# Order of the first loads and of the output bias in a cross-attention and ternary FFN layer

## What was changed

The block ahead of the branch issues the mask row and the first two slices of wk and ctx. x, in two loads of two tiles each, and the last two slices of wk and ctx are issued behind the branch, ahead of wq. bo moves from behind wo to behind wv, ahead of the gate weights. TensorE takes the third slice of keys ahead of the turns of x, and the fourth between the turns of the first two tiles and those of the last two.

```diff
--- before.py
+++ after.py
@@ -570,7 +570,7 @@
         self.pS, self.pE = c["banks"][0:QT, 0:4, 0:2 * WIN], c["banks"][0:CH, 0:4, :]
         self.pN = bank[6].bitcast(BF16)[:, 0:B * SQ]
         self.pO = bank[4:6]
-        self.x_loaded = [sem(f"x_loaded{j}") for j in range(TILES)]
+        self.x_loaded = [sem(f"x_loaded{b}") for b in range(B)]
         self.wk_loaded, self.ctx_loaded = ([sem(f"{n}{k}") for k in range(KC)] for n in ("wk_loaded", "ctx_loaded"))
         self.row_loaded, self.counted, self.flagged, self.constant = sem("row_loaded"), sem("counted"), sem("flagged"), sem("constant")
         self.wq_loaded, self.wv_loaded, self.mask_loaded = sem("wq_loaded"), sem("wv_loaded"), sem("mask_loaded")
@@ -593,11 +593,18 @@
     def first_loads(self, sp):
         c, d = self.c, self.d
         sp.dma_start(c["mask_row"], d["mask"].rearrange("b k -> (b k)").rearrange("(a n) -> a n", a=1)).then_inc(self.row_loaded, 16)
-        for j in range(TILES):
-            sp.dma_start(c["x"][:, j * H:(j + 1) * H], d["x"][j * QT:(j + 1) * QT, :]).then_inc(self.x_loaded[j], 16)
-        for k in range(KC):
-            sp.dma_start(c["wk"][:, k, :], d["wk"][k * P:(k + 1) * P, :]).then_inc(self.wk_loaded[k], 16)
-            sp.dma_start(c["ctxT"][:, k, :], d["ctx"][0, k * P:(k + 1) * P, :]).then_inc(self.ctx_loaded[k], 16)
+        for k in range(2):
+            self.load_keys(sp, k)
+
+    def load_keys(self, sp, k):
+        c, d = self.c, self.d
+        sp.dma_start(c["wk"][:, k, :], d["wk"][k * P:(k + 1) * P, :]).then_inc(self.wk_loaded[k], 16)
+        sp.dma_start(c["ctxT"][:, k, :], d["ctx"][0, k * P:(k + 1) * P, :]).then_inc(self.ctx_loaded[k], 16)
+
+    def load_x(self, sp, b):
+        c, d = self.c, self.d
+        sp.dma_start(c["x"][:, 2 * b * H:2 * (b + 1) * H].rearrange("p (a n) -> p a n", a=2),
+                     d["x"][2 * b * QT:2 * (b + 1) * QT, :].rearrange("(a p) n -> p a n", p=QT)).then_inc(self.x_loaded[b], 16)
 
     def load_mask(self, sp, w, loaded):
         for b in range(B):
@@ -605,16 +612,20 @@
 
     def next_loads(self, sp):
         c, d = self.c, self.d
+        for b in range(B):
+            self.load_x(sp, b)
+        for k in range(2, KC):
+            self.load_keys(sp, k)
         sp.dma_start(c["wq"], d["wq"].rearrange("(c p) n -> p c n", p=P)).then_inc(self.wq_loaded, 16)
         sp.dma_start(c["bias"][:], d["bias"]).then_inc(self.bias_loaded, 16)
         self.load_mask(sp, 0, self.mask_loaded)
         sp.dma_start(c["bv"][:], d["bv"].to_broadcast([CH, H])).then_inc(self.bv_loaded, 16)
         sp.dma_start(c["wv"], d["wv"].rearrange("(c p) n -> p c n", p=P)).then_inc(self.wv_loaded, 16)
+        sp.dma_start(c["bo"][:], d["bo"].to_broadcast([P, H])).then_inc(c["bo_loaded"], 16)
 
     def late_loads(self, sp):
         c, d = self.c, self.d
         sp.dma_start(c["wo"][:], d["wo"].rearrange("(c p) n -> p c n", p=P)).then_inc(c["wo_loaded"], 16)
-        sp.dma_start(c["bo"][:], d["bo"].to_broadcast([P, H])).then_inc(c["bo_loaded"], 16)
 
 
     def pool_constants(self, pool):
@@ -648,7 +659,7 @@
     def norm(self, dve):
         nc, c = self.nc, self.c
         for j in range(TILES):
-            dve.wait_ge(self.x_loaded[j], 16)
+            dve.wait_ge(self.x_loaded[j // 2], 16)
             nc.vector.bn_stats(c["stats"][:, j, :], c["x"][:, j * H:(j + 1) * H])
         nc.vector.drain()
         for j in range(TILES):
@@ -969,10 +980,12 @@
         def _(pe):
             p.pe_keys(pe, 0)
             p.pe_keys(pe, 1)
-            for j in range(TILES):
+            p.pe_keys(pe, 2)
+            for j in range(2):
                 p.turn(pe, j)
-            p.pe_keys(pe, 2)
             p.pe_keys(pe, 3)
+            for j in range(2, TILES):
+                p.turn(pe, j)
             p.pe_queries(pe, 0)
             p.turn_mask(pe, 1)
             p.pe_queries(pe, 1)
```

## What the kernel has to compute

```python
# per sequence: x 224x512, ctx 750x512, mask 750; 16 heads of 32
def layer(x, ctx, mask):
    x = x + attention(layernorm(x), ctx, ctx, mask)     # q = n@Wq+bq, k = ctx@Wk+bk, v = ctx@Wv+bv
    ...                                                 # softmax(q k^T / sqrt(32), masked) v, then @Wo + bo
    return x + ffn(layernorm(x))

def ffn(x):                                             # inner width 2048
    gate = silu(bitlinear(x, w_gate))
    return bitlinear(gate * bitlinear(x, w_up), w_down)

def bitlinear(x, w):                                    # rows of x to 8 bits, w to -1, 0, 1 times its mean magnitude
    return act_quant(x) @ weight_quant(w).T
```

## Where the time went without the edit

| what | before |
|---|---|
| time, median of 3 runs | 184.62 us (184.27 to 185.77) |
| profiled execution: time, span of the slowest core | 183.4 us, 179.2 us |
| spans of the eight cores | 176.4 to 179.2 us |
| busy: TensorE, VectorE, ScalarE, GpSimd | 143.0, 112.9, 80.1, 18.8 us |
| chain that ended last: TensorE, VectorE, issue, ScalarE, DMA | 48%, 34%, 6%, 4%, 4% |
| TensorE's first matmul (keys), first query matmul | 9.84 us, 24.34 us |

### Profiler output for the unedited kernel

How to read it: one execution, slowest core, us unless ns; L and a number is a source line. 1 busy time by engine, 2 the same in 40 slices (tenths; PEclk the granted TensorE clock), 3 DMA queues, 4 the chain that set the end, 5 groups by cost and what they waited for, 6 DMA issues and landing times.

```text
span 179.1 us, 2689 instructions; the slowest of 8 cores (176.4 to 179.2 us)
## 1 busy us (share of the span) xinstructions
PE 143.0 (80%) x1054; PEld 80.1 (45%) x1054; DVE 112.9 (63%) x200; ACT 80.1 (45%) x92; POOL 18.8 (11%) x25
## 2 busy tenths in 40 slices
PE   0089999999987947978994980599999998999590
PEld 0045754554533334545441440255555665565480
DVE  0083150336999984599937069647889999688510
ACT  5000401669950014499940040434989195383500
POOL 3020000000005500000001001592100100000200
PEclk9999999999999995899998798589999999999879
DMA  4999899999999406800000000000000000001102
GB/s 121 242 312 214 151 327 350 328 359 335 312 310 287 172 0 194 273 11 0 4 0 0 0 4 0 0 0 0 0 4 0 0 2 25 30 0 51 51 0 62
DMA packets 7858, 20.27 MB, mean 113 GB/s; under 512 B 721, under 2 KB 1713, under 8 KB 6818
## 3 DMA queue, kind: packets, MB, share of 16 engines
q1 hardware_dynamic: 7714, 19.95, 36.7%
q10 hardware_dynamic: 128, 0.11, 0.2%
HBM read 19.15 MB, written 0.92 MB: 112 GB/s over the span
## 4 chain that ended last, share of the span: by engine, by line
PE 48%; DVE 34%; issue 6%; ACT 4%; DMA 4%; SPq 1%; DVEq 0%; ACTq 0%
PE banks L257 8%; PE banks L773 7%; PE banks L764 7%; PE banks L235 7%; DVE rs_kept L724 6%; DVE mx_kept L700 4%; DMA ctx_or_x_kept<-in_ctx 4%; PE banks L302 3%; PE banks L836 3%; DVE raw_kept L380 3%; PE banks L787 2%; DVE m_hmax L384 2%; PE banks L289 2%; DVE up_bf_kept L137 2%; PE banks L854 2%
## 5 line engine op out<-in xcount | busy, mean ns | idle before, releaser
L745 ACT ACTIVATE turning_kept<-banks,mcol_kept 96x896 f32<-96x896 f32 x16 | 15.2, 1000 | 28.4 <-PE banks L839 28.4
L724 DVE RECIPROCAL rs_kept<-banks 128x224 f32<-128x224 f32 x8 | 12.4, 1552 | 14.3 <-PE banks L858 14.3
L773 PE MATMUL banks<-ctx_or_x_kept,shared_kept 128*128 128x384 f32 x32 | 13.5, 585 | 9.8 <-DMA ctx_or_x_kept<-in_ctx 9.8
L700 DVE TENSOR_REDUCE mx_kept<-banks 112x8 f32<-112x1536 f32 x8 | 14.0, 1753 | 10.1 <-PE banks L812 10.1
L235 PE MATMUL banks<-wo_kept,wv_or_o_kept 128*112 128x512 f32 x32 | 16.2, 655 | 3.1 <-DVE x_kept L344 2.8
L257 PE MATMUL banks<-gate_bf_kept,ctx_or_x_kept 128*112 128x512 bf16 x64 | 17.4, 396 | 0.6 <-ACT ctx_or_x_kept L311 0.6
L257 PE MATMUL banks<-up_bf_kept,ctx_or_x_kept 128*112 128x512 bf16 x64 | 17.1, 391 | 0.0
L787 PE MATMUL banks<-wv_or_o_kept,ctx_or_x_kept 128*96 128x512 f32 x32 | 15.2, 607 | 0.0
L380 DVE TENSOR_TENSOR raw_kept<-raw_kept,banks 112x512 f32<-112x512 f32 x16 | 10.9, 683 | 6.6 <-ACT raw_kept L316 6.5
L316 ACT ACTIVATE raw_kept<-banks,m_gu 112x512 f32<-112x512 f32 x16 | 11.0, 685 | 8.8 <-PE banks L257 8.8
L773 PEld LDWEIGHTS banks<-ctx_or_x_kept,shared_kept 128*128 128x128 f32 x32 | 7.3, 234 | 14.9 <-DMA shared_kept<-in_wk 9.8
(11 more groups left out here) (105 smaller groups left out, 228.2 us busy)
## 6 DMA issues: line engine op xcount, KB each, us to landing
raw_kept<-in_gate SPq DMA_DIRECT2D x4, 1024.0 KB, 19.9
raw_kept<-in_up SPq DMA_DIRECT2D x4, 1024.0 KB, 26.3
raw_kept<-in_down SPq DMA_DIRECT2D x4, 1024.0 KB, 7.8
shared_kept<-in_wk SPq DMA_DIRECT2D x4, 256.0 KB, 6.9
shared_kept<-in_wq SPq DMA_DIRECT2D x1, 1024.0 KB, 9.1
wv_or_o_kept<-in_wv SPq DMA_DIRECT2D x1, 1024.0 KB, 13.9
wo_kept<-in_wo SPq DMA_DIRECT2D x1, 1024.0 KB, 33.1
x_kept<-in_x SPq DMA_DIRECT2D x4, 224.0 KB, 4.4
```

Of the source, the lines that this page charges most:

```text
L700: self.nc.vector.tensor_reduce(out, self.pS.rearrange("q j (a k) -> q j a k", a=2), AX.X, ALU.max, negate=True).then_inc(self.max_done, 1)
L724: nc.vector.reciprocal(c["rs"][:, n % 2, :], self.pO[n % 2][:, SQ:2 * SQ]).then_inc(self.inverted, 1)
L745: self.nc.scalar.activation(self.c["p"][n % 2][:, half], self.pE[:, :, half * SQ:(half + 1) * SQ], ACT.Exp, scale=SCALE, bias=self.c["mcol ...
L773: ins = self.nc.tensor.matmul(self.pK[m][:, 0:KEYS], self.c["wk"][:, k, m * P:(m + 1) * P], self.c["ctxT"][:, k, :], start=(k == 0), stop= ...
```

## Timing with the edit

Change in run time: -1.0%.

The time falls by about 1%: the ratio of the changed kernel to the one before is 0.9899, 95% interval 0.9853 to 0.9946, which on 184.62 us is 1.9 us; the prediction had 6.2 us.

The account below looks back on a forecast made before the run. The prediction took the start to be held by SyncE's thirteen load issues and ctx's first landing, and the maxima by slowed operations: 184.6 - 3.7 - 3.0 = 177.9, with possible further waits 178.4 us, range 176 to 182.

Parts of the forecast that it names:

- strongest way to the other side: Late x starts norm, turns and queries 3 us later, and late gate weights stall ScalarE's query copies: 187 us; slower 0.03.
- The small operations on the maxima: VectorE's operations beside GpSimd's bias addition, 56.38 to 59.94 us: loading the bias ahead of gate gains about 3.0 us.
- The gate weights: Loads behind the moved bias: they come 256 KB later, but ScalarE finds them loaded today.
- The start: Five issues ahead of the branch: keys start about 4.3 us sooner, 0.6 taken off ahead of the queries, gain 3.7 us.
- copies no longer hidden: Copies of the last two turns, now right ahead of the queries and hidden before: 0.6 us taken off the gain.

## Afterwards

### Why the prediction was wrong

The forecast was 178.4 us (176 to 182), 6.2 us faster; measured were 1.9 us, some 182.7. The direction held, the size was off by a factor of three, and most of the miss is one term. The two losses that the prediction named as its strongest way to the other side, x landing late and gate stalling ScalarE, did occur, but far from the 187 us that it gave them.

**The small operations on the maxima (forecast 3.0 us, worth 0.2 in the median of the cores).** The prediction saw that VectorE's operations took 1.22 and 1.30 us while GpSimd added the output bias and 0.21 and 0.20 us otherwise, found them in the chain of waits, and booked the whole excess as gain. The step that failed is the overlap: it did not ask what else the next step waits for. The slowing is real and went away as forecast. But behind the last scores TensorE still has twelve value matmuls of 5.39 us in all, and the next step, TensorE's turning of the maxima, needs both these and the maxima. On the core whose rows the prediction read, TensorE waited 1.31 us ahead of that step instead of 0.87: 0.4 of the 3.0. With the bias loaded ahead of the gate weights and nothing else changed, the operations took 0.22 and 0.20 us, VectorE then stood idle for 2.05 us until the values came, the maxima were turned 0.2 us earlier in the median of the cores (62.9 instead of 63.1), and the kernel took 183.56 us against 183.99 and 184.48. The other way round, with the early first loads and the bias left in its old place, it took 182.67 and 183.47 us, which is the gain of the whole change. The main cause of the small gain is this: two engines fed the same step, the chain showed the one that came last, and without the slowing that step could have started at most 0.9 us earlier, on most cores no earlier at all. One core of the kernel before lost 1.0 us in another place, where the addition slowed a step of gate's quantisation from 0.69 to 1.70 us ahead of the last scores.

**The gate weights (forecast: loaded in time, with 0.5 us set aside for waits further on; in fact late).** The prediction noted that the bias puts 256 KB ahead of the gate weights and that ScalarE finds these loaded, without asking by how much. Before, the last gate slice landed at 37.4 us in the median, and ScalarE read it 4.1 us after its landing in the median, 1.6 on one core. After, it lands at 41.3, 3.9 later, while the work ahead wants it some 2 us sooner: more than that slack. The bias alone put it 2.4 us later, the order of the first loads alone 2.1 us. ScalarE waits, and behind it the sum over gate and VectorE's first use of it: the gain of 2.0 us at the last query matmul is 1.2 us at that sum. On the slowest core of the profiled execution the sum comes 9.8 us after the last query instead of 6.2; TensorE stood idle for 3.37 us there, its granted clock fell to 0.50, and 2.2 us more are lost between the sum and the last scores. With the bias alone moved the sum comes 6.2 or 6.3 us after the last query on every core, and with the early first loads and the bias in its old place 6.2 to 6.4, so it is the two moves together that use the slack up. With ScalarE's wait taken away, every core is back at the 6.2 us of before between the two, and the slowest cores' spans are about 1.3 us shorter than with the wait. Its time fell further, to 178.76 and 179.53 us; the part of that which lies outside the spans is not explained.

**The start (forecast 3.7 us at the queries, measured 2.2).** The step itself was right: the branch ahead of all work was held by SyncE's thirteen load issues, with five of them the engines pass it near 5.0 us, and the keys start 4.6 us earlier in the median (forecast 4.3). What was mis-sized is the way from there to the queries, 14.2 us before and 16.6 after, where the prediction allowed 0.6 us for copies no longer hidden (0.78 measured). Two slices of keys are issued ahead of the branch; the third is issued behind x. The prediction had x at 8 to 10 us and three slices for TensorE to work on meanwhile; x's two loads landed at 10.8 and 12.8 in the median, and the third slice at 14.0, about when TensorE was done with two. On five cores TensorE waited 0 to 0.6 us for it, on one 1.66, on two 2.77 and 2.99; on these two the granted clock fell from 1.00 to 0.50, and the queries started at 25.3 and 24.5 us, later than the median of before (24.1). With both loads of x moved ahead of the branch the spread of the first query matmul over the cores shrank from 21.0 to 25.3 down to 21.1 to 22.1, but the median moved by only 0.4. Most of the rest lies in what TensorE itself does between: the 0.78 us for the copies, and 8 instead of 6 key matmuls that follow each other at 0.64 us instead of 0.32, some 0.6 us. Why more of them are slow after the earlier start was not tried.

Gains by medians of the cores, from the start to the end: 2.2 us at the queries, 0.2 lost among the queries, 0.8 lost to gate, nothing more from the maxima, 1.2 at the turning of the maxima, 1.6 at the end of the span, 1.9 in the time.

The Trainium skill's page "SBUF — State Buffer", section "Who interferes with whom", holds that only the port pair shared by VectorE and GpSimd causes contention, that it is an exclusive lock, and that a VectorE instruction with two SBUF inputs contends with a GpSimd instruction that reads SBUF. The traces agree: 112x32 operations with two SBUF inputs took about 1.2 to 1.3 us beside GpSimd's additions (4.93 us for four, 1.27 each) and 0.2 us without them, in the kernel before and where, with the early first loads, the bias in its old place met them. That rule gives the slowing; it does not say whether anyone waited for it.

### What to carry to other kernels

An operation that a neighbour slows is worth what the second-latest input of the next step allows: ask what else that step waits for, and when it was done, before booking the excess. Where loads share one queue, as here, a load put ahead delays those behind it (256 KB of bias: the gate weights 2.4 us), and whatever speeds up the start makes the later loads due sooner; compare each landing with the time of its use, and subtract both shifts from that slack. When work starts earlier on less data, check that the next piece lands before the first is used up, on the worst core.

### What the runs showed of the hardware

The load rate falls steeply in the stretch in which the mask lands (before at 18.3 and 20.9 us, after at 19.3 and 22.4) with the value bias close behind it (23.0 in both), and in the changed kernel again ahead of the landing of the output bias (28.7). Each of these loads is a row of memory repeated to 96 or 128 partitions. The transfer rate in 40 slices of 0.6 us from 10 to 34 us, core 4 before:

```profile
GB/s 264 285 307 296 353 347 273 273 356 246 116 104 110 40 52 52 98 111 287 352 225 307 372 335 362 253 369 328 396 396 314 341 355 355 314 300 355 314 314 328
```

and core 4 after:

```profile
GB/s 321 241 323 310 312 215 248 283 204 297 275 290 221 138 130 106 96 153 274 291 328 307 314 236 109 164 174 232 294 253 399 300 396 287 328 328 382 328 396 369
```

Before, it drops from about 300 to 40 to 116 GB/s between 16 and 20.8 us; after, there is a second dip to 109 to 232 GB/s at 24.4 to 26.8 us. By the bytes, at the 314 to 396 GB/s of the slices around, the 256 KB of the output bias would be worth 0.7 to 0.8 us; moved ahead of gate alone, it made gate 2.4 us later. That the repeated rows are the cause fits in time, but was not tried by itself; in the second dip the value weights are under way too (they land at 27.0).
